# Layer 0's gated recurrence: both norms from one variance, gates from shifted inputs by scaled weights, gelu issued behind the square root

## The chip, the cores and the metric

The kernel runs on all 8 cores of one Trainium2 chip. Each core computes one sequence of the batch on its own. A core has a matrix engine (TensorE, PE), a vector engine (VectorE, DVE), an engine for activation functions (ScalarE, ACT), GpSimd (POOL) and a queue that issues transfers (SyncE, SP). The engines run their own instruction lists in order and wait for each other by semaphores. The time is that of the slowest core, in microseconds: the median of 3 runs of the kernel before is 409.05 us (408.93 to 409.73).

## The reference

A decoder of four layers over tokens of shape (8, 256, 128), each with self-attention (of some kind), cross-attention and a feed-forward part. The change touches only the first of the twelve parts, a gated recurrence with a gated MLP behind it:

```python
def rmsnorm(x, gamma):
    n = jnp.linalg.norm(x, axis=-1, keepdims=True)
    return x / n * (gamma / SCALE)                    # SCALE = 128 ** -0.5
def hawk(x, ...):
    u = x @ input_w.T
    gate, z = jnp.split(u, 2, axis=-1)
    z = causal_dwconv(z, conv_w, conv_b)              # 4 taps per channel
    fg = z @ gates_w.T + gates_b
    forget, inp = jnp.split(fg, 2, axis=-1)
    alpha = jnp.exp(-8.0 * softplus(forget_base) * sigmoid(forget))
    beta = jnp.sqrt(1.0 - alpha ** 2 + 1e-06)
    xs = beta * sigmoid(inp) * z
    h = scan(h = alpha * h + xs)
    return gelu(gate) * h @ output_w.T
def gated_mlp(x, ...):
    u = x @ grow_w.T
    gate, v = jnp.split(u, 2, axis=-1)
    return gelu(gate) * v @ shrink_w.T
# the part: x is already _layernorm(x), and its result is added to the stream
x = x + hawk(rmsnorm(x, hawk_norm_gamma), ...)
x = x + gated_mlp(rmsnorm(x, gmlp_norm_gamma), ...)
...
x = x + _L0_attn_ref(_layernorm(x, axis=-1), ...)
```

## The kernel before

Tokens are held turned: 128 channels on the partitions, 256 tokens along the free axis, so that a product of a 128x128 weight with the tokens is one fp32 matmul of 256 columns. The residual stream is X, the normed stream inside the first part is Y, a normed operand is XN. `banks` (PS) is the accumulator memory with eight banks; bank 4 (CENTRED) holds the centred tokens, bank 5 (VARIANCE) their variance, bank 7 takes throwaway products.

A norm goes through five helpers: `norm_centre` (a product with a centring matrix), `norm_square` on ScalarE, `norm_variance` (a product with a matrix of 1/128), `norm_invert` (Ln and Exp with a scale of -0.5 on ScalarE) and `norm_scale` on VectorE. `keep_warm` issues products of constants that nobody reads, to keep TensorE busy in a wait; they are called fillers in what follows and stand at line 363. `load_table` runs an activation on one scrap element, so that the table of the function named is loaded at that point if it isn't there; each of them that really switches shows an ACT_TABLE_LOAD.

The order of work on each engine is the order in which the code is written: there is no scheduler. Each engine has one function (`tensor` from line 1252, `scalar` from 1735, `vector` from 1971, `gpsimd` from 2454), and semaphores with absolute counts tie them together. SyncE issues all loads in one row at the start: columns, tokens, matrices, the weights of this part (line 1233), context tokens, and then the rest.

In the first part, before: the layer norm is applied to Y (line 1992, `norm_scale` 0), Y is squared again and normed to XN (`norm_scale` 1), which is the operand of the two input products (lines 1277 and 1279). VectorE copies the convolution's input into `hk_padded` (1997), three zeros ahead of it, and computes the four taps (2000 to 2009). Two gate products follow (1283, 1285), two sigmoids (1755, 1758), the decay (1763), its square (1767), one minus it (2014), Ln and Exp for the root (1770, 1772), the state (2016), the scan (2018), the product with the gate (2021) and the output product (1290). The gate's gelu (1752) is computed right after the input products. Then Y grows by the output (2023), is normed once more (`norm_scale` 2), and the gated MLP runs: four grow products (1296 to 1302), two gelus (1778, 1780), two multiplications (2028, 2031), two shrink products (1308, 1309), Y plus them (2033) and X plus Y (2035), upon which the next part centres X (368). GpSimd prepares the decay's rate meanwhile.

## Time and profile before

| | kernel before |
|---|---|
| median of 3 runs | 409.05 us (408.93 to 409.73) |
| the profiled execution | 409.51 us |
| its span on the slowest core (7) | 408.0 us |
| spans of the eight cores | 405.4 to 408.0 us |
| mean granted TensorE clock | 0.991 on core 7, 0.995 to 1.000 on the others |
| busy: PE, DVE, ACT, POOL | 90%, 43%, 42%, 8% |
| chain that ended last: PE, DVE, ACT, issue | 70%, 11%, 7%, 8% |

The span goes from the first instruction of a core to its last; the execution's time has 1.5 us more around it. TensorE's busy share counts the fillers. The granted clock is the share of 2.4 GHz that the chip allows TensorE; 0.50 is 1.2 GHz. In a timeline row the columns are the start in us from the span's begin, the busy time in us, the engine, the line, the operation, what it writes and from what, the sizes and the count, and in brackets how long the engine was idle ahead of it and who released it. "x2" for an fp32 matmul of this kernel is one product in the code.

### The profile page before, as it was taken

The page shows a single profiled execution, that of the slowest core. Times are in us where ns is not written, and L with a number is a line of the kernel's source. Part 1 is how long each engine was busy: PE and PEld are TensorE (multiplying, and loading weights), DVE is VectorE, ACT ScalarE, POOL GpSimd, SP SyncE. Part 2 cuts the span into 40 slices and gives each one's busy share as a digit, 9 for nine tenths or more (in the row PEclk, how much of TensorE's full clock was granted, in tenths as well). Part 3 has the DMA queues.
Part 4 walks back from the last instruction along what each step waited for, and adds up shares of the span by engine and source line. Part 5 has one row for each costly group of instructions (what it writes and reads, how often), then busy time and mean ns, then how long its engine had stood idle before and what let it go on. Part 6 is the DMA issues. An engine that isn't in the chain of part 4 may idle for free.

```text
span 408.0 us, 8933 instructions; the slowest of 8 cores (405.4 to 408.0 us)
## 1 busy us (share of the span) xinstructions
PE 365.8 (90%) x2982; PEld 254.8 (62%) x2982; DVE 174.0 (43%) x478; ACT 171.9 (42%) x392; POOL 32.2 (8%) x96
## 2 busy tenths in 40 slices
PE   1989998989998999998889889999999999888796
PEld 1777755667654476666557677877755476444574
DVE  1232383264366335921153232425266238665322
ACT  1545355363338332532641223216137434876231
POOL 0610100042011010000000000000010020100000
PEclk9999999999999999999999999789999999999999
DMA  7999930000000000000000000000000000000000
GB/s 180 321 288 206 346 132 2 2 2 2 0 2 2 2 0 2 2 2 0 2 1 2 0 2 2 0 2 1 2 1 2 2 2 2 2 2 4 1 2 13
DMA packets 4635, 15.65 MB, mean 38 GB/s; under 512 B 651, under 2 KB 2603, under 8 KB 3952
## 3 DMA queue, kind: packets, MB, share of 16 engines
q1 hardware_dynamic: 4592, 15.08, 13.0%
q8 instruction: 26, 0.43, 0.4%
q14 instruction: 17, 0.14, 0.1%
HBM read 14.95 MB, written 0.13 MB: 37 GB/s over the span
## 4 chain that ended last, share of the span: by engine, by line
PE 70%; DVE 11%; issue 8%; ACT 7%; DMA 1%; DVEq 1%; POOL 0%; ACTq 0%; SPq 0%; POOLq 0%
PE banks L363 12%; PE banks L450 7%; PE banks L744 4%; PE banks L634 4%; PE banks L544 3%; PE banks L375 3%; PE banks L758 2%; PE banks L779 2%; PE banks L368 2%; PE banks L627 2%; PE banks L1037 2%; PE banks L1090 2%; PE banks L1104 2%; DVE maxima L926 2%; DMA constants<-in_consts 1%
## 5 line engine op out<-in xcount | busy, mean ns | idle before, releaser
L363 PE MATMUL banks<-constants 128*128 128x256 bf16 x804 | 103.1, 278 | 0.4 <-ACT arena L1741 0.4
L363 PEld LDWEIGHTS banks<-constants 128*128 128x128 bf16 x804 | 79.3, 100 | 19.0 <-issue 3.3
L868 ACT ACTIVATE arena<-banks 128x512 f32<-128x512 f32 x80 | 44.8, 596 | 25.7 <-PE banks L661 21.9
L926 DVE TENSOR_REDUCE maxima<-banks 128x2 f32<-128x512 f32 x73 | 47.2, 686 | 16.7 <-PE banks L544 11.0
L544 PE MATMUL banks<-key_stacks,query_stacks 64*128 64x256 bf16 x192 | 34.4, 268 | 1.1 <-ACT query_stacks L513 0.8
L634 PE MATMUL banks<-query_stacks,key_stacks 64*128 64x256 bf16 x192 | 30.1, 266 | 4.6 <-ACT maxima_as_rows L853 2.5
L634 PEld LDWEIGHTS banks<-query_stacks,key_stacks 64*128 64x128 bf16 x192 | 14.3, 94 | 17.7 <-issue 17.4
L371 ACT ACTIVATE squared_tokens<-banks 128x256 f32<-128x256 f32 x14 | 5.4, 383 | 41.3 <-PE banks L368 41.3
L744 PE MATMUL banks<-arena,values_and_ones 128*32 128x256 f32 (+1 forms) x304 | 22.6, 381 | 0.0
L450 PE MATMUL banks<-query_parts,query_selectors 128*128 128x256 bf16 x144 | 20.6, 276 | 1.2 <-DVE query_parts L423 0.6
L513 ACT ACTIVATE query_stacks<-banks 128x512 bf16<-128x512 f32 (+1 forms) x26 | 13.4, 531 | 16.8 <-PE banks L450 16.4
L386 DVE TENSOR_TENSOR normed_tokens<-banks,inverse_deviation 128x256 f32<-128x256 f32 x12 | 5.1, 424 | 35.7 <-ACT inverse_deviation L381 35.7
L450 PE MATMUL banks<-key_parts,key_selectors 128*128 128x256 bf16 x144 | 19.2, 275 | 0.2
L661 PE MATMUL banks<-maxima_as_rows,minus_selectors 64*128 64x512 bf16 x64 | 19.2, 376 | 0.0
L513 ACT ACTIVATE key_stacks<-banks 128x256 bf16<-128x256 f32 (+1 forms) x22 | 9.9, 480 | 18.7 <-PE banks L450 18.6
L438 POOL TENSOR_TENSOR key_parts<-key_parts 128x256 f32<-128x256 f32 x6 | 3.7, 612 | 178.4 <-ACT key_parts L433 178.4
L450 PEld LDWEIGHTS banks<-query_parts,query_selectors 128*128 128x128 bf16 x144 | 12.0, 96 | 8.0 <-issue 6.2
L544 PEld LDWEIGHTS banks<-key_stacks,query_stacks 64*128 64x128 bf16 x192 | 12.1, 94 | 7.2 <-issue 5.9
L943 POOL TENSOR_TENSOR maxima<-maxima 128x8 f32<-128x8 f32 x38 | 7.6, 199 | 114.5 <-DVE maxima L926 91.6
L450 PEld LDWEIGHTS banks<-key_parts,key_selectors 128*128 128x128 bf16 x144 | 13.3, 96 | 4.6 <-issue 2.0
L357 ACT ACT_TABLE_LOAD x12 | 15.4, 1283 | 0.2
L954 DVE RECIPROCAL inverse_sums<-banks 128x8 f32<-128x8 f32 x24 | 5.0, 207 | 21.5 <-PE banks L779 21.0
(588 smaller groups left out, 621.0 us busy)
## 6 DMA issues: line engine op xcount, KB each, us to landing
weights<-in_w SPq DMA_DIRECT2D x2, 1378.0 KB, 28.9
weights<-in_w SPq DMA_DIRECT2D x1, 1636.0 KB, 20.3
weights<-in_w SPq DMA_DIRECT2D x1, 1635.5 KB, 14.6
alibi_offsets<-in_offsets SPq DMA_DIRECT2D x2, 512.0 KB
weights<-in_w SPq DMA_DIRECT2D x1, 962.0 KB, 25.8
weights<-in_w SPq DMA_DIRECT2D x1, 961.5 KB, 23.8
key_selectors<-in_kselect SPq DMA_DIRECT2D x1, 768.0 KB, 8.1
query_selectors<-in_qselect SPq DMA_DIRECT2D x1, 768.0 KB, 8.5
```

Source lines behind the costliest of these rows:

```text
L357: nc.scalar.activation(table_scrap[:, i:i + 1], C("one"), function)
L363: nc.tensor.matmul(PS[:, bank, 0:T], ONES16[:, 0:128], ONES16[:, 0:T], start=True, stop=True)
L368: nc.tensor.matmul(PS[:, CENTRED, 0:T], K("centre"), src, start=True, stop=True).then_inc(centred, 1)
L375: nc.tensor.matmul(PS[:, VARIANCE, 0:T], K("mean"), SQ[:, :], start=True, stop=True).then_inc(variance_ready, 1)
L450: last = nc.tensor.matmul(PS[:, bank, T * half:T * half + T], select[:, quarter, half, part, :], top16(parts[:, a % 2, part, :]), start=(p ...
L513: nc.scalar.activation(stack_at(slot)[:, part], PS[:, SLOTS[slot][3], part], ACT.Copy).then_inc(stacks_by_scalar, 1)
L544: return nc.tensor.matmul(out, queries[:, 128 * qt:128 * qt + 128], keys, start=first, stop=False, skip_group_check=True)
L634: nc.tensor.matmul(turned_bank(n)[:, T * kt + first_query:T * kt + T], keys[:, 128 * kt:128 * kt + 128], queries[:, first_query:T], start= ...
L661: return nc.tensor.matmul(turned_bank(n).rearrange("p (k t) -> p k t", k=TT), MINUS[rows, n % PER_GROUP, :], repeated(ROWS[rows, g % 2, :] ...
L744: last = nc.tensor.matmul(PS[32 * j:32 * j + 32, 6, first_query:T], VA[:, kt, n % HEADS, :], PT[:, n % 8, T * kt + first_query:T * kt + T] ...
L868: nc.scalar.activation(PT[:, n % 8, :], turned_bank(n), ACT.Exp, scale=scale).then_inc(heads_raised, 1)
L926: last = nc.vector.tensor_reduce(top, source.rearrange("p (q k) -> p q k", q=TT), AX.X, ALU.max)
```

## The change

Four things change in the first part, and the counts of all later norms fall by one, which changes nothing else.

- The norms: the first `norm_invert` takes a bias of zero instead of eps, and `norm_scale` 0 writes XN with the gain straight from the centred tokens. The layer norm's own factor is computed beside it (FIRST_LOG, FIRST_RSTD), and Y is written later, behind the convolution.
- The gates: VectorE multiplies the gate weights by each of the four taps ahead of the norm, once their load has landed. TensorE adds four products for each gate, with inputs that are shifted by one token each, to a product of the gate weights with the broadcast convolution bias. The convolution itself stays, for the state.
- ScalarE: the gate's gelu and its table load stand behind the root's Exp, and one further load of the Ln table behind them.
- The MLP: the second gelu's product is the second instead of the third, and the last addition adds the shrink products to X, to which Y has been added before.

The numbers of fillers change from 16 and 15 to 7, from 19 to 2, from 53 to 42 and from 8 to 4.

```diff
+        hk_scaled_gates = arena(3072, 4, 256)
+        FIRST_LOG, FIRST_RSTD = KEEP[:, 1, :], KEEP[:, 2, :]
...
@@ tensor
-                keep_warm(pe, 16, 7)
-                norm_variance(pe, 1)
-                keep_warm(pe, 15, 7)
                 pe.wait_ge(weights_loaded[0], 16 * WEIGHT_PARTS)
-                pe.wait_ge(normed, 2)
+                for gate in range(2):
+                    nc.tensor.matmul(PS[:, 1 + gate, 0:T], W("hk_gates", 128 * gate, 128), C("hk_cb").to_broadcast([128, T]),
+                                     start=True, stop=False)
+                keep_warm(pe, 7, 7)
+                pe.wait_ge(normed, 1)
...
-                keep_warm(pe, 19, 7)
-                pe.wait_ge(conv_step, 4)
-                nc.tensor.matmul(PS[:, 1, 0:T], W("hk_gates", 0, 128), hk_conv, start=True,
-                        stop=True).then_inc(product_ready, 1)
-                nc.tensor.matmul(PS[:, 2, 0:T], W("hk_gates", 128, 128), hk_conv, start=True,
-                        stop=True).then_inc(product_ready, 1)
-                keep_warm(pe, 53, 7)
+                keep_warm(pe, 2, 7)
+                pe.wait_ge(gates_scaled, 4)
+                pe.wait_ge(copied_by_vector, 1)
+                pe.wait_ge(gpsimd_ready, 1)
+                for gate in range(2):
+                    for k in range(4):
+                        last = nc.tensor.matmul(PS[:, 1 + gate, 0:T], hk_scaled_gates[:, k, 128 * gate:128 * gate + 128],
+                                                hk_padded[:, k:k + T], start=False, stop=(k == 3))
+                    last.then_inc(product_ready, 1)
+                keep_warm(pe, 42, 7)
...
@@ scalar
-                norm_invert(act, 0, C("eps"))
-                act.wait_ge(normed, 1)
-                norm_square(act, Y[:, :])
+                norm_invert(act, 0, C("zero"))
+                nc.scalar.activation(FIRST_LOG, PS[:, VARIANCE, 0:T], ACT.Ln, bias=C("eps")).then_inc(first_logged, 1)
+                act.wait_ge(first_logged, 1)
+                nc.scalar.activation(FIRST_RSTD, FIRST_LOG, ACT.Exp, scale=-0.5).then_inc(first_inverted, 1)
...
                 nc.scalar.activation(SQ[:, :], LOG[:, :], ACT.Exp, scale=0.5).then_inc(activation_ready, 1)
+                load_table(ACT.Gelu, 0)
+                act.wait_ge(product_ready, 2)
+                nc.scalar.activation(hk_gate, PS[:, 0, 0:T], ACT.Gelu).then_inc(activation_ready, 1)
+                load_table(ACT.Ln, 3)
                 act.wait_ge(inner_ready, 1)
...
@@ vector
+                dve.wait_ge(weights_loaded[0], 16 * WEIGHT_PARTS)
+                for k in range(4):
+                    nc.vector.tensor_scalar(hk_scaled_gates[:, k, :], W("hk_gates"), C("hk_cw", k), None,
+                                            ALU.mult).then_inc(gates_scaled, 1)
                 dve.wait_ge(residual_ready, 1)
-                norm_scale(dve, 0, PS[:, CENTRED, 0:T], Y[:, :])
-                dve.wait_ge(normed, 1)
-                norm_scale(dve, 1, Y[:, :], XN[:, :], gain=C("hk_g1"))
+                norm_scale(dve, 0, PS[:, CENTRED, 0:T], XN[:, :], gain=C("hk_g1"))
...
+                dve.wait_ge(first_inverted, 1)
+                nc.vector.tensor_tensor(Y[:, :], PS[:, CENTRED, 0:T], FIRST_RSTD, ALU.mult).then_inc(first_scaled, 1)
...
+                dve.wait_ge(activation_ready, 6)
                 nc.vector.tensor_tensor(hk_gate, hk_gate, hk_product, ALU.mult).then_inc(vector_ready, 1)
...
+                nc.vector.tensor_tensor(X[:, :], X[:, :], Y[:, :], ALU.add).then_inc(first_added, 1)
...
-                nc.vector.tensor_tensor(Y[:, :], Y[:, :], PS[:, 2, 0:T], ALU.add).then_inc(inner_ready, 1)
-                dve.wait_ge(inner_ready, 2)
-                nc.vector.tensor_tensor(X[:, :], X[:, :], Y[:, :], ALU.add).then_inc(residual_ready, 1)
+                dve.wait_ge(first_added, 1)
+                nc.vector.tensor_tensor(X[:, :], X[:, :], PS[:, 2, 0:T], ALU.add).then_inc(residual_ready, 1)
```

TensorE from the second variance product to the fillers behind the output product, before (L363 fillers, L375 variance, L1277 and L1279 input products, L1283 and L1285 gates, L1290 output product):

```order
L375 MATMUL banks<-squared_tokens,constants 128x256
L363 MATMUL banks<-constants 128x256 x15
L1277 MATMUL banks<-normed_tokens,weights 128x256
L1279 MATMUL banks<-normed_tokens,weights 128x256
L363 MATMUL banks<-constants 128x256 x19
L1283 MATMUL banks<-arena,weights 128x256
L1285 MATMUL banks<-arena,weights 128x256
L363 MATMUL banks<-constants 128x256 x53
L1290 MATMUL banks<-arena,weights 128x256
```

TensorE in the changed kernel, from the first and only variance product of the two norms (L380) to the output product (L1299; L368 fillers, L1275 and L1276 transposes of the context, L1279 bias products, L1283 and L1285 input products, L1293 gates):

```order
L1275 MATMUL banks<-constants,context_tokens 128x128
L1276 MATMUL banks<-constants,context_tokens 128x128
L1279 MATMUL banks<-columns,weights 128x256 x2
L368 MATMUL banks<-constants 128x256 x7
L1283 MATMUL banks<-normed_tokens,weights 128x256
L1285 MATMUL banks<-normed_tokens,weights 128x256
L368 MATMUL banks<-constants 128x256 x2
L1293 MATMUL banks<-arena 128x256 x8
L368 MATMUL banks<-constants 128x256 x42
L1299 MATMUL banks<-arena,weights 128x256
```

The second variance product with its 15 fillers is gone, the two bias products stand ahead of the input products, and eight products stand where two did.

ScalarE from the second norm's Ln to the root's Exp, before (L357 table loads, L1752 gelu, L1755 and L1758 sigmoids, L1763 decay, L1767 its square, L1770 and L1772 the root):

```order
L379 ACTIVATE log_variance<-banks,columns 128x256
L381 ACTIVATE inverse_deviation<-log_variance 128x256
L357 ACTIVATE table_scrap<-columns 128x1
L1752 ACTIVATE arena<-banks 128x256
L357 ACTIVATE table_scrap<-columns 128x1
L1755 ACTIVATE arena<-banks,columns 128x256
L1758 ACTIVATE arena<-banks,columns 128x256
L357 ACTIVATE table_scrap<-columns 128x1
L1763 ACTIVATE arena<-arena,lambdas 128x256
L357 ACTIVATE table_scrap<-columns 128x1
L1767 ACTIVATE arena<-arena 128x256
L1770 ACTIVATE log_variance<-arena,columns 128x256
```

ScalarE in the changed kernel, from the layer norm's own factor (L1754, L1756) to the gate's gelu (L1780) (L362 table loads, L1759 the context's copy, L1761 and L1764 sigmoids, L1769 decay, L1775 and L1777 the root):

```order
L1754 ACTIVATE kept<-banks,columns 128x256
L1756 ACTIVATE kept<-kept 128x256
L362 ACTIVATE table_scrap<-columns 128x1
L1759 ACTIVATE context<-banks 128x256
L1761 ACTIVATE arena<-banks,columns 128x256
L1764 ACTIVATE arena<-banks,columns 128x256
L362 ACTIVATE table_scrap<-columns 128x1
L1769 ACTIVATE arena<-arena,lambdas 128x256
L1772 ACTIVATE arena<-arena 128x256
L1775 ACTIVATE log_variance<-arena,columns 128x256
L1777 ACTIVATE squared_tokens<-log_variance 128x256
L362 ACTIVATE table_scrap<-columns 128x1
```

The gelu with its table load moved from ahead of the sigmoids to behind the root.

## Rows read from the trace of the kernel before

**Rows 1.** The list of cores: span and mean granted clock.
```profile
core 7: 408.0 us, clock 0.991
```

**Rows 2.** Timeline, core 7, norms: start, us, engine, line, operation.
```profile
12.27 0.67 PE L375 MATMUL banks<-squared_tokens,constants 128*128 128x256 f32 x2
...
14.13 0.42 DVE L386 TENSOR_TENSOR inner<-banks,inverse_deviation 128x256 f32<-128x256 f32 x1 [4.21 <-ACT inverse_deviation L381]
...
17.07 0.48 DVE L388 SCALAR_TENSOR_TENSOR normed_tokens<-inner,columns,inverse_deviation 128x256 f32<-128x256 f32 x1 [2.52 <-ACT inverse_deviation L381]
...
17.70 0.67 PE L1277 MATMUL banks<-normed_tokens,weights 128*128 128x256 f32 x2 [0.19 <-DVE normed_tokens L388]
```

**Rows 3.** Load of this layer's weights: issue in the timeline; size and landing time.
```profile
2.47 0.90 SPq L1233 DMA_DIRECT2D weights<-in_w  x2
...
weights<-in_w SPq DMA_DIRECT2D x2, 352.0 KB, 6.6
```

**Rows 4.** Timeline, core 7, gates and recurrence.
```profile
18.48 0.42 DVE L1997 COPY arena<-banks 128x256 f32<-128x256 f32 x1 [0.92 <-PE banks L1277]
...
22.34 5.95 PE L363 MATMUL banks<-constants 128*128 128x256 bf16 x53
...
22.60 0.47 ACT L1758 ACTIVATE arena<-banks,columns 128x256 f32<-128x256 f32 x1
...
23.10 1.28 ACT L357 ACT_TABLE_LOAD   x1
...
26.59 0.42 ACT L1772 ACTIVATE squared_tokens<-log_variance 128x256 f32<-128x256 f32 x1
...
28.44 0.42 DVE L2021 TENSOR_TENSOR arena<-arena 128x256 f32<-128x256 f32 x1
...
29.12 0.67 PE L1290 MATMUL banks<-arena,weights 128*128 128x256 f32 x2 [0.83 <-DVE arena L2021]
```

**Rows 5.** Timeline, core 7, gated MLP from its norm to the next centring.
```profile
30.97 0.67 PE L375 MATMUL banks<-squared_tokens,constants 128*128 128x256 f32 x2
...
32.74 1.28 ACT L357 ACT_TABLE_LOAD   x1
...
34.23 0.38 ACT L1778 ACTIVATE arena<-banks 128x256 f32<-128x256 f32 x1
...
34.78 0.42 DVE L2028 TENSOR_TENSOR arena<-arena,banks 128x256 f32<-128x256 f32 x1 [1.47 <-ACT arena L1778]
...
34.83 0.59 PE L1302 MATMUL banks<-normed_tokens,weights 128*128 128x256 f32 x2
...
35.09 0.38 ACT L1780 ACTIVATE arena<-banks 128x256 f32<-128x256 f32 x1 [0.48 <-PE banks L1300]
...
36.05 0.42 DVE L2031 TENSOR_TENSOR arena<-arena,banks 128x256 f32<-128x256 f32 x1 [0.84 <-ACT arena L1780]
...
36.72 0.67 PE L1308 MATMUL banks<-arena,weights 128*128 128x256 f32 x2 [0.43 <-DVE arena L2031]
...
37.66 1.25 PE L363 MATMUL banks<-constants 128*128 128x256 bf16 x10
...
37.93 0.42 DVE L2033 TENSOR_TENSOR inner<-inner,banks 128x256 f32<-128x256 f32 x1 [1.47 <-PE banks L1309]
...
39.03 0.67 PE L368 MATMUL banks<-residual,constants 128*128 128x256 f32 x2
```

**Rows 6.** Core 7: PE behind an idle piece; two stretches, PEclk third from end.
```profile
86.82 0.22 PE L1356 MATMUL banks<-ident,small_arena 128*45 128x128 bf16 x1 [1.53 <-DVE small_arena L2094]
...
83.50:87.00 3.50, 1.97 (x11) 1.33 (x9) 2.76 (x5) 2.99 (x9) 3.39 (x6) 1.00 0.01 2
...
261.00:267.50 6.50, 6.50 (x33) 5.17 (x33) 2.91 (x11) 0.93 (x3) 0.00 (x0) 0.50 0.00 0
```

**Rows 7.** Core 0: a stretch, PEclk third from the end.
```profile
261.50:264.50 3.00, 3.00 (x16) 2.11 (x14) 2.22 (x10) 0.42 (x1) 0.00 (x0) 0.50 0.00 0
```

**Rows 8.** Timeline, core 4: fillers at half clock.
```profile
10.60 1.48 PE L363 MATMUL banks<-constants 128*128 128x256 bf16 x6
```

160 lines of the change are left out of this document (80 added, 80 removed).

## The prediction

> **What bounds the kernel now.** I read the core list first, then the timeline of the slowest core from 12 to 39 us with the chain of waits beside it, then the granted clock in stretches, and last the DMA table. The slowest core needs 408.0 us at a mean granted clock of 0.991 [rows 1]. The layer that is changed lies between 8 and 39 us. The reader is to see in it one instruction at a time on the path, handed from engine to engine, and TensorE filling every wait with throwaway products (line 363). So busy shares tell nothing here. What counts is the time from the start of one link to the start of the next. Nothing later is tied to the clock on the wall except DMAs, and the weights for this layer land about 6.6 us after their issue at 2.47 us, near 9.5 us [rows 3]. A link that is saved here therefore moves all that follows.
>
> **Part 1, one norm instead of two.** Before, VectorE scales at 14.13, and then a square, a variance product, a logarithm, an exponential and a second scaling stand between it and the first weight product at 17.70 [rows 2]. Now the first scaling is of the form of the second: 0.48 us, and 0.15 us from its end to TensorE (17.07 + 0.48 to 17.70). The product starts at 14.13 + 0.48 + 0.15 = 14.76. Gain 2.94 us. TensorE is free by then if its clock is up. After the variance product at 12.27 come two transposes (to about 13.0), two bias products of a broadcast column (nearest rows: from the first shrink product at 36.72 to the fillers behind the second at 37.66 are 0.94, so 0.51 and then 0.43 [rows 5]; twice that at half clock) and seven fillers of 0.11, so it is done at about 14.7. At half clock six fillers take 1.48 [rows 8], and on cores where the clock rises that late TensorE holds the product back by up to 0.5. I take nothing for that and keep 0.5 for the range.
>
> The stalls that go leave other work late: the two bias products and VectorE's four scalings of the gate weights now wait for the weights' load. Behind VectorE's wait stands the norm's scaling, and all else waits for that. Landing near 9.5, plus four instructions of at most 0.48 (a 256-wide copy is 0.42 [rows 4], the dearest scaling 0.48 [rows 2]), makes 11.4 against a need at 14.1. Hidden by 2.7 us. ScalarE's two extra instructions (second reciprocal root, about 1.1) and the Sigmoid table lie in the time in which it would idle until the gates. VectorE's new product for the kept norm lies behind the convolution, where it waits for the gate anyway: nothing.
>
> **Part 2, gates without the convolution.** Before, from the copy at 18.48 to the second sigmoid at 22.60 are 4.12 us [rows 4]. Now: copy 0.42 and 0.15 to TensorE, then eight fp32 products. Seven intervals of 0.43 and one full product of 0.67 are 3.68, and 0.10 to ScalarE. Sum 4.35. This part thus loses 0.23: four vector steps go, but six products come, and ScalarE can use the second gate only after the eighth. The loss is bounded from both sides: 0 if the intervals overlap better than a pair does, 0.5 if each takes the 0.5 of the first interval. Together with part 1 the table load for Exp moves from 23.10 to 20.39, 2.71 us earlier.
>
> **Part 3, gelu behind the square root.** Square, one-minus, Ln and Exp keep their intervals. In the time frame of before, the last Exp ends at 26.59 + 0.42 = 27.01 [rows 4]. Then a Gelu table load stands on ScalarE, and from load to gelu is 34.23 - 32.74 = 1.49 us, the gelu 0.38, the hand-over to VectorE 0.17 (34.61 to 34.78) [rows 5]. The product with the gate starts at 29.05; the scan would allow it at 28.44. Loss 0.61. A load of 1.28 us was hidden before and now lies beside the scan, and what sticks out is this 0.61. A further switch back to Ln (1.5) is behind it, ahead of the next square; that square reads Y, which is complete only some 1.9 us after the gate product starts (0.68 to the output product's start, 0.78 to VectorE as from 17.70 to 18.48, 0.42), and gelu to that point leaves 0.6 over. Below, the term is 0 if the engine hands over earlier than the one row shows.
> The Trainium skill (ScalarE: Activation LUTs, What ACT_TABLE_LOAD costs) puts a switch at the 1283 ns load plus a drain of about 1380 ns, some 2.66 us. By that, the gelu would be 1.2 us later still and the whole change would be worth 1.2 us less; but here from the load's start to the next real activation is 1.49 us, so the sum goes by the row.
>
> **Part 4, the gated MLP.** The second gelu gets its product one place earlier, and the value products come third and fourth. The fourth product starts at 34.83 and ends at 35.42 as before. The second multiplication started at 36.05, which is 0.6 us after that end, where others need 0.1 [rows 5]. I can't name what holds it. If it was the second gelu (35.09 + 0.38 = 35.47, now 0.4 earlier), up to 0.5 comes back; if it is the product, nothing does. I take 0.25.
>
> **Part 5, the last addition.** One of two 0.42 us additions goes: the interval from 37.93 to 39.03 would shrink by 0.53. But ten fillers, unchanged in number, start at 37.66 and leave TensorE free only at about 38.78 [rows 5]. So 0.25.
>
> **Sum at full clock:** 2.71 - 0.61 + 0.25 + 0.25 = 2.6 us.
>
> **Part 6, the clock.** After the gates TensorE issues 42 fillers where there were 53. In before they begin at 22.34, last 5.95 and the output product follows at 29.12 [rows 4], 0.83 us idle. Now the gate products end near 19.6, 42 fillers of 0.11 reach to 24.3, and the output product comes at 29.12 - 2.10 = 27.0. TensorE is idle for 2.7 us in one piece. The longest piece I find in the trace is 1.53 us, before 86.82, in a stretch with 1.97 us busy of 3.5, and the clock stays at 1.00 there [rows 6]. But a fall does exist: at 261 us, behind a stretch of very small products (33 columns), it goes to 0.50, which is 1.2 GHz, and on core 7 stays there beyond 267 [rows 6], on core 0 for 3 us and a little more [rows 7]. The new gap is emptier than either, so I expect a fall on most cores, in the gap or soon behind it.
> Price, by rows at half clock (a filler 0.21 instead of 0.11 by [rows 8], an fp32 product 0.86 instead of 0.43): the output product loses 0.43, the eleven fillers ahead of the variance product 1.1; that product started 1.85 us after the output product (29.12 to 30.97 [rows 4, 5]) and now gets TensorE after 3.2. If the clock comes back after some 3 us, 1.0 to 1.4 remain. I take 1.1, since the time is that of the slowest of eight cores, and not every core will fall.
> The Trainium skill (TensorE: Matmul & The Clock Gate, Part 1) says the gate knows two levels and that recent activity alone keeps the higher one. Idleness would then cost what the stretch at 261 us shows; the trace agrees that only 1.00 and 0.50 occur.
>
> **Total:** 2.6 - 1.1 = 1.5 us. The profiled execution took 409.51 (span 408.0), so its like would be 408.0. The runs' median, 409.05, is 0.46 below it, as core 7 had the long low stretch here. 409.05 - 1.5 rounds to 407.5.
>
> **Rivals.**
> A, the forecast, 407.5: gap of 2.7 us, half clock for some 3 us on the slowest core. For it: the fall at 261 with TensorE never idle. Against: no idle gap in the trace made one. Chance 0.52; its own range 406.8 to 408.2.
> B, the clock holds: 409.05 - 2.6 = 406.4. For it: 1.97 busy of 3.5 is borne [rows 6]. Chance 0.36.
> C, parts of the gain are not there: the clock rises late at the start (0.5), the eight products go at 0.5 each (0.3), parts 4 and 5 bring nothing (0.5), and the fall costs its full 1.4. That leaves about 0, 409.0. Chance 0.07.
> D, slower: the low clock that the gap sets off lasts as on core 7 at 261, near 7 us, through the variance product (0.86) and the fifteen fillers ahead of the MLP (3.2), where the norm that they cover needs 2.49 (12.27 to 14.76). With the 1.35 from before that is 1.35 + 4.06 - 2.49 = 2.9, already more than 2.6. With the four grow products, the shrink pair and ten fillers at half clock it would be 2.9 + 1.7 + 0.9 + 1.0 = 6.5, so 413. It decides from about 6.7 us of low clock behind the output product on; just beyond that point the time is 409 to 410. Chance 0.05.
>
> **Numbers.** Predicted 407.5. B lies at 406.4 with some 0.5 of its own either way, so the low end is 405.9; the high end, 408.8, takes in A and most of C. About 0.2% (0.8 us) is what this measurement can tell from no change. Faster by more than that: B and nearly all of A, 0.87. Within: C, 0.08. Slower: 0.05.
>
> **What would show it.** The first weight product 0.63 after the norm's scaling, with no TensorE work between. The second sigmoid 4.3 to 4.4 us after the copy. The gate product released by ScalarE's gelu, not the scan, 0.6 late. The output product 2.1 us earlier than 29.12, and ahead of it 2.6 to 2.8 us of idle TensorE with the granted clock at 0.50 in or behind it on most cores. The centring product for the next layer 2.6 earlier on a core without a fall, about 1.5 on one with it. Wrong makes it a clock of 1.00 on all cores from 24 to 34 us (then B), a table load that takes 2.7, or a product held back beyond 14.8.

## The result and the profile after

The changed kernel takes 408.38 us (median of 20 runs), the kernel before 409.10 us in the same session. The ratio of the two is 0.9981, 95% interval 0.9973 to 0.9989: a gain of 0.8 us, between 0.45 and 1.1. The prediction was 407.5 us, a gain of 1.5. A few runs, here two of over 427 us, in which all four cores of one die ran at a mean clock of 0.89 to 0.92, are in no ratio of this text.

The list of cores of the changed kernel, four of its eight rows (core, span, mean granted clock):

```profile
core 0: 403.4 us, clock 0.996
core 1: 405.8 us, clock 0.987
...
core 4: 406.0 us, clock 0.987
...
core 6: 402.4 us, clock 0.996
```

The answer to [rows 1]: the slowest core went from 408.0 to 406.0 us, and its clock fell from 0.991 to 0.987. The best core here gained much more than the slowest. That is the result in short: the layer became about 3 us shorter, and two thirds of that went back to the clock on the core that counts.

The timeline of core 6 of the changed kernel, which kept its clock (start, us, engine, line, operation; in brackets the idle time ahead and who ended it):

```profile
9.19 1.14 DVE L2003 TENSOR_SCALAR arena<-weights,columns 128x256 f32<-128x256 f32 x4 [0.85 <-DMA weights<-in_w]
...
12.12 1.03 PE L1279 MATMUL banks<-columns,weights 128*128 128x256 f32 x4
...
13.26 0.48 DVE L393 SCALAR_TENSOR_TENSOR normed_tokens<-banks,columns,inverse_deviation 128x256 f32<-128x256 f32 x1 [2.93 <-ACT inverse_deviation L386]
...
13.89 0.67 PE L1283 MATMUL banks<-normed_tokens,weights 128*128 128x256 f32 x2
...
14.66 0.42 DVE L2008 COPY arena<-banks 128x256 f32<-128x256 f32 x1 [0.92 <-PE banks L1283]
...
15.34 3.69 PE L1293 MATMUL banks<-arena 128*128 128x256 f32 x16
...
19.13 0.47 ACT L1764 ACTIVATE arena<-banks,columns 128x256 f32<-128x256 f32 x1 [1.25 <-PE banks L1293]
...
23.55 1.28 ACT L362 ACT_TABLE_LOAD   x1
...
24.17 0.69 DVE L2032 TENSOR_TENSOR_SCAN arena<-arena 128x256 f32<-128x256 f32 x1
...
24.96 0.37 ACT L1780 ACTIVATE arena<-banks 128x256 f32<-128x256 f32 x1
...
25.43 0.42 DVE L2036 TENSOR_TENSOR arena<-arena 128x256 f32<-128x256 f32 x1 [0.57 <-ACT arena L1780]
26.11 0.67 PE L1299 MATMUL banks<-arena,weights 128*128 128x256 f32 x2 [2.49 <-DVE arena L2036]
```

The reader is to see: the weights' four scalings are done at 10.3, long before they are needed (on core 5, the latest, at 12.37, ahead of a norm's scaling at 14.62); the norm's scaling at 13.26 is followed by the first weight product 0.63 later; eight products take 3.69; the product with the gate is released by the gelu and no longer by the scan; and TensorE stands idle for 2.49 us ahead of the output product. Now the same place on core 4, the slowest:

```profile
26.68 1.16 PE L1299 MATMUL banks<-arena,weights 128*128 128x256 f32 x2 [2.49 <-DVE arena L2036]
...
27.64 2.55 PE L368 MATMUL banks<-constants 128*128 128x256 bf16 x11
...
29.98 0.67 PE L380 MATMUL banks<-squared_tokens,constants 128*128 128x256 f32 x2
```

Cores 2, 3, 5 and 7 had a longer idle piece, 2.77 or 2.78 us (experiment 10 says why), and kept their clock; core 2:

```profile
27.88 0.67 PE L1299 MATMUL banks<-arena,weights 128*128 128x256 f32 x2 [2.77 <-DVE arena L2036]
```

And two stretches of core 4, once behind the gap and once in layer 2 (length, then busy time and count of PE, PEld, DVE, ACT, POOL; PEclk is third from the end):

```profile
27.00:30.00 3.00, 3.00 (x14) 2.01 (x14) 0.84 (x2) 0.82 (x3) 0.00 (x0) 0.50 1.08 255
...
262.00:265.50 3.50, 3.50 (x18) 2.44 (x17) 2.20 (x10) 0.93 (x3) 0.00 (x0) 0.50 0.00 0
```

The output product takes 1.16 instead of 0.67, eleven fillers 2.55 instead of 1.36, at a granted clock of 0.50, which is 1.2 GHz. What TensorE did before the first fall: 42 fillers, and then nothing for 2.49 us. The low stretch runs from about 26.8 to 30.2, so it begins just behind the start of the output product. Only cores 1 and 4 of the profiled execution have it, and both also have the long form of a second fall, near 259 us. They are the two cores whose stretch from the first square to the first weight product is the longest (4.16 and 4.06, at most 3.75 on the others); whether that has to do with it was not tested.

To split the time, I cut the layer at instructions that exist in both kernels. Starts to starts, core 0 of either kernel (on both, the six fillers ahead of the first variance product take 1.49, which is half speed by their duration, though the column of the granted clock shows 1.00 there; neither has a fall in the layer), and core 4 of the changed kernel:

```
                                        before   after   gain   forecast   after, core 4
first square -> first weight product     6.79     3.75   3.04     2.94        4.06
-> table load for Exp                    5.39     5.73  -0.34    -0.23        5.66
-> output product                        6.02     6.48  -0.46    -0.61        6.48
-> first grow product                    4.34     4.40  -0.06     0           5.79
-> first shrink product                  3.27     2.75   0.52     0.25        2.75
-> centring for the next part            2.31     2.03   0.28     0.25        2.03
sum                                     28.12    25.15   2.97     2.60       26.77
```

The sum of the rows is good to 0.01 or 0.02. The first row differs from core to core, 5.96 to 6.96 before and 3.34 to 4.16 after, 2.87 shorter in the mean of eight cores. All rows below it together are 0.06 longer than before. A fall costs 5.79 - 4.40 = 1.39 us on the core that has it. Behind the layer, the stretch from that centring to the centring ahead of the small products of layer 2 is 0.3 shorter too (208.54 to 208.81 before on the eight cores, 208.27 to 208.34 after), of which more below.

The second fall exists in both kernels and was in [rows 6, 7]. In every profiled execution (but those with fillers put there) it has one of three forms, read off the stretch between the two centring products around it: none (19.95 us), short (20.87 to 20.91), long (22.52 to 22.55). In the short form the granted clock is at 0.50 for 3.4 us, in the long one for 6.8. The long one costs 1.65 more than the short one, the short one 0.94 more than none. In the profiled execution of before one core of eight had the long form, in that of after six.

A second view, over all timed runs, takes the mean span of the cores with the same mean clock. A clock near 0.995 is one short fall in the whole span:

```
kernel       cores at 0.995: mean span   share of cores at 0.992 or lower   clock of the slowest core
before       406.24 (202 of 392)         27%                                0.991 or 0.992 in 38 of 49 runs
after        403.31 (22 of 144)          84%                                0.987 in 18 of 18 runs
```

At equal clock the change is worth 2.9 us, as the stretches say. A mean clock of 0.992 tells of one low stretch more than 0.995, be it at the gap or at the long second fall; 0.987 tells of both. The time is that of the slowest of eight cores, and in every run of after that core had lost both at the gap and, by its mean clock, at a long second fall.

### The profile page after: what moved, and what is told of

It is laid out like the page before. It is cut to its first block, busy times and chain, and to the rows that moved or that the text cites. A ratio compares the mean times of both kernels' runs of the same rounds, so it can differ in the third digit from the quotient of the medians.

```text
span 406.0 us, 8855 instructions; the slowest of 8 cores (402.4 to 406.0 us)
## 1 busy us (share of the span) xinstructions
PE 364.5 (90%) x2940; PEld 253.7 (62%) x2940; DVE 175.1 (43%) x482; ACT 172.5 (42%) x392; POOL 32.0 (8%) x96
## 4 chain that ended last, share of the span: by engine, by line
PE 74%; DVE 9%; issue 8%; ACT 6%; DMA 1%; DVEq 1%; ACTq 0%; SPq 0%; POOL 0%; POOLq 0%
PE banks L368 13%; PE banks L455 8%; PE banks L639 4%; PE banks L749 4%; PE banks L549 3%; PE banks L380 2%; PE banks L763 2%; PE banks L784 2%; PE banks L373 2%; PE banks L632 2%; PE banks L1042 2%; PE banks L1109 2%; DVE maxima L931 2%; PE banks L666 1%; PE banks L1027 1%
## 5 line engine op out<-in xcount | busy, mean ns | idle before, releaser
L368 PE MATMUL banks<-constants 128*128 128x256 bf16 x748 | 98.5, 281 | 0.4 <-ACT arena L1750 0.4
L368 PEld LDWEIGHTS banks<-constants 128*128 128x128 bf16 x748 | 74.5, 101 | 19.3 <-issue 3.5
```

The costliest lines, as they stand in the source:

```text
L368: nc.tensor.matmul(PS[:, bank, 0:T], ONES16[:, 0:128], ONES16[:, 0:T], start=True, stop=True)
```

## The experiments

All ratios are to the kernel before, measured on the same chip beside it. Where two variants are set side by side, it is by these ratios; their runs were partly on different chips. My theory was that the 2.5 us of idle TensorE ahead of the output product lowers the clock, and that the rest of the change works as in the sum. The rivals were that the fall belongs to something else (the sparse products of layer 2, or an accident of the cores), or that a part of the change does not bring what it should.

**1. Fill the gap.** In the changed kernel:

```diff
-                keep_warm(pe, 42, 7)
+                keep_warm(pe, 62, 7)
```

> The changed kernel with 62 fillers instead of 42 ahead of the output product, so that its 2.49 us of idle TensorE shrink to about 0.35. Theory (clock): the gap lets the granted clock fall to 0.50 at 26 us on some cores, which costs them 1.65 us (from the first square to the next part's centring 26.8 against 25.1 us), and the slowest core is one of them. Filled, no core falls there, the stretch is 25.1 to 25.3 on all eight, and the time is 0.8 to 1.6 below that of the changed kernel: ratio to before 0.994 to 0.9965. Rival (the change simply gains less): fillers bring nothing, ratio 0.998, or they hold the output product back and it is slower.

Measured: 406.79 us (406.39 to 408.48), ratio 0.9944 (0.9928 to 0.9961). The timeline of TensorE, core 4 of this variant:

```profile
20.80 6.93 PE L368 MATMUL banks<-constants 128*128 128x256 bf16 x62
28.03 0.67 PE L1299 MATMUL banks<-arena,weights 128*128 128x256 f32 x2 [0.31 <-DVE arena L2036]
28.54 1.36 PE L368 MATMUL banks<-constants 128*128 128x256 bf16 x11
```

No core of the profile falls there: from output product to grow product it is 4.40 or 4.41. The cores at 0.995 have a mean span of 403.33, the same as after's 403.31; only more of them are there (23 of 48). So twenty throwaway products bring 1.5 us, and they bring it by the clock alone. Of the 2.9 us at equal clock 2.3 arrive; what is missing goes with the second fall, as 25 of 48 cores still have 0.992 or less, against 55 of 168 of before beside them.

**2. Make the same gap in the kernel before.**

```diff
-                keep_warm(pe, 53, 7)
+                keep_warm(pe, 38, 7)
```

> The kernel before with 38 fillers instead of 53 ahead of the output product, so 2.5 us of idle TensorE at 26.6 instead of 0.83 and nothing else. Theory (clock): the granted clock falls to 0.50 in or behind that gap on some cores, for some 3.5 us, as in the changed kernel; the slowest core has it together with the long fall at 261 us and needs 1.65 us more: 410.8, ratio 1.004. Rival (fewer fillers are neutral, the fall in the changed kernel has another cause): 409.2, ratio 1.000.

Measured: 410.93 us, ratio 1.0047 (1.0030 to 1.0064). The list of cores of this variant:

```profile
core 2: 408.2 us, clock 0.987
core 3: 406.9 us, clock 0.995
core 4: 406.1 us, clock 0.996
core 5: 409.9 us, clock 0.987
```

And TensorE on its core 0:

```profile
29.96 0.67 PE L1290 MATMUL banks<-arena,weights 128*128 128x256 f32 x2 [2.46 <-DVE arena L2021]
30.47 2.30 PE L363 MATMUL banks<-constants 128*128 128x256 bf16 x11
32.57 1.06 PE L375 MATMUL banks<-squared_tokens,constants 128*128 128x256 f32 x2
```

Nothing of the change is in this kernel, only 2.46 us of idle time, and the clock falls on seven of eight cores, all but core 3. On core 0 it falls behind the output product, whose 0.67 is full speed; the fillers and the variance product pay. On each of the seven the low stretch lasts 3.4 us. The price is 5.45 to 5.79 against 4.33 in the stretch to the grow product, 1.1 to 1.5. Experiments 1 and 2 together settle the cause: with the gap the fall comes in either kernel, and without the gap it doesn't occur. They don't settle on which cores it comes: core 3 here kept its clock with 2.47 us idle, and four cores of the changed kernel did so with 2.77 or more.

**3. The second fall.** The output products of layer 2's gated attention have 33 columns; a function issues them in four blocks. In the kernel before, four fillers were put between the blocks:

```diff
                 block_outputs(pe, 0)
+                keep_warm(pe, 4, 4)
                 block_outputs(pe, 1)
+                keep_warm(pe, 4, 4)
                 block_outputs(pe, 2)
+                keep_warm(pe, 4, 4)
                 block_outputs(pe, 3).then_inc(product_ready, 1)
```

> The kernel before with 12 fillers more between the small products (33 columns) of the gated attention of layer 2, which stand on TensorE's path and add 12 times 0.11 = 1.3 us. Theory (clock): the second fall, at 261 us, comes from that sparse stretch; with the fillers it vanishes on most cores. It costs a core 0.94 when short and 2.6 when long, and the slowest core has it long, so the time falls by 1.3 (407.8, ratio 0.997). Rival (the fall has nothing to do with how sparse the stretch is): the clock falls there as before and the time is 410.4, ratio 1.003.

Measured: 410.22 us, ratio 1.0014 (1.0001 to 1.0028), so slower. The stretch from 258 to 262 us on core 4 of this variant:

```profile
258.00:262.00 4.00, 4.00 (x40) 3.79 (x38) 1.05 (x3) 0.67 (x2) 0.00 (x0) 1.00 0.00 0
```

And of core 4 of experiment 1's variant, which has no fillers there and a short fall:

```profile
258.00:262.00 4.00, 4.00 (x31) 3.51 (x31) 1.48 (x7) 0.59 (x2) 0.00 (x0) 0.80 0.00 0
```

The fillers do keep the clock, on five of eight cores. But they lie on the path and cost more than a short fall, 406.34 at full clock against 405.33 of before, and where the clock falls nevertheless, it falls for the long time. Since the slowest core decides, fewer falls on the others bring nothing. The 0.997 that the theory gave was missed.

**4. The same in the changed kernel, without and with the filled gap.**

> The changed kernel with the same 12 fillers at the small products, gap of 2.49 us left in. Theory: the second fall is gone, the first stays on some cores, so against the kernel before with these fillers the gain is 2.9 less 1.65 on the slowest core: 1.3, ratio to the plain kernel before 0.994. Rival (the gain at full clock is only 0.8): 0.8 below the kernel before with these fillers.

> The changed kernel with 62 fillers ahead of the output product and the 12 fillers at the small products: no sparse stretch in either place. Theory: no fall on any core, mean clock near 1.00, the whole gain at full clock shows: 2.7 to 2.9 below the kernel before with the 12 fillers, about 405, ratio 0.990. Rival (the gain at full clock is only 0.8): 0.8 below it, about 407.

Measured: 409.62 us, ratio 1.0008 (0.9987 to 1.0029), and 407.58 us, ratio 0.9944 (0.9922 to 0.9966). With the gap left open, four of eight cores fall at 26 to 31 us though all but one hold their clock in layer 2: the fall at the gap comes without one in layer 2. With the gap filled, the fillers in layer 2 add nothing (0.9944 both times), where 0.990 was expected. This repair is dropped.

**5. The gelu back at its early place.** The changed kernel with a filled gap (56 fillers):

```diff
+                load_table(ACT.Gelu, 0)
+                act.wait_ge(product_ready, 2)
+                nc.scalar.activation(hk_gate, PS[:, 0, 0:T], ACT.Gelu).then_inc(activation_ready, 1)
                 load_table(ACT.Sigmoid, 1)
                 act.wait_ge(tiles_transposed, 2)
...
                 nc.scalar.activation(SQ[:, :], LOG[:, :], ACT.Exp, scale=0.5).then_inc(activation_ready, 1)
-                load_table(ACT.Gelu, 0)
-                act.wait_ge(product_ready, 2)
-                nc.scalar.activation(hk_gate, PS[:, 0, 0:T], ACT.Gelu).then_inc(activation_ready, 1)
-                load_table(ACT.Ln, 3)
```

> The changed kernel with the gap filled (as e1), and the gate's gelu with its table load back ahead of the Sigmoid table, so that nothing is loaded between the root and the gate product; 56 fillers, as the wait is shorter. Theory: behind the root the gelu's load held the gate product for 0.57 us beyond the scan (prediction 0.61); ahead of the sigmoids it lies in ScalarE's wait for the gate products, which ends at about 17.4 to 18.0, while Gelu load, gelu, Sigmoid load take until about 17.9 and the context's copy 0.4 more. So the stretch from the first square to the centring falls by 0.2 to 0.5 and the time by as much against e1. Rival: the table loads ahead of the sigmoids now end last, sigmoids start 0.5 late, nothing is won or 0.3 lost.

Measured: 406.53 us, ratio 0.9953 (0.9941 to 0.9965), against 0.9944 of experiment 1. VectorE on core 4:

```profile
25.24 0.69 DVE L2031 TENSOR_TENSOR_SCAN arena<-arena 128x256 f32<-128x256 f32 x1
26.10 0.42 DVE L2035 TENSOR_TENSOR arena<-arena 128x256 f32<-128x256 f32 x1 [0.17 <-DVE arena L2031]
```

The gate product is released by the scan again, and from table load to output product it is 6.09 instead of 6.49 (6.36 on cores 3 and 7, which meet the memset of experiment 10): 0.4 gained where it was expected. But the stretch from the next centring to that of layer 2 is 208.71 to 208.85 on all eight cores instead of 208.3, and the 0.4 is gone. A delay has come at another place instead; experiment 9 looks at such shifts.

**6. Gates from the convolved input.** Experiment 1 with two gate products behind the taps, and neither scaled weights nor bias products (the fillers ahead of the input products are 15 and those behind them 19 here; the 62 stay):

```diff
-                pe.wait_ge(gates_scaled, 4)
...
-                for gate in range(2):
-                    for k in range(4):
-                        last = nc.tensor.matmul(PS[:, 1 + gate, 0:T], hk_scaled_gates[:, k, 128 * gate:128 * gate + 128],
-                                                hk_padded[:, k:k + T], start=False, stop=(k == 3))
-                    last.then_inc(product_ready, 1)
+                pe.wait_ge(conv_step, 4)
+                for gate in range(2):
+                    nc.tensor.matmul(PS[:, 1 + gate, 0:T], W("hk_gates", 128 * gate, 128), hk_conv, start=True,
+                                     stop=True).then_inc(product_ready, 1)
```

> The changed kernel with the gap filled (as e1), but the gates again as two products of the convolved input, without scaled weights and bias products. Theory (prediction, part 2): eight products take 0.23 more than four vector steps and two products, so the second sigmoid comes 0.2 earlier than in e1 and the time is 0.2 below e1, ratio to before about 0.994. Rival: the shifted inputs are worth something (0.3 to 1 us), and the time is above e1 by that.

Measured: 406.17 us, ratio 0.9936 (0.9922 to 0.9950). From first weight product to table load 5.39 instead of 5.73: the 0.34 that the change lost here comes back. But on all eight cores the stretch from first grow to first shrink product is 3.05 instead of 2.75, so that from the first weight product to the centring the mean of the cores is 21.46 against 21.37 of experiment 1: the layer behind the norm is no shorter, and the ratio lies within the other's interval. Two rows of core 4 show a further loss:

```profile
15.43 0.42 DVE L1997 COPY arena<-banks 128x256 f32<-128x256 f32 x1 [0.92 <-PE banks L1280]
...
22.56 0.92 DVE L2017 TENSOR_SCALAR arena<-arena 128x256 f32<-128x256 f32 x1 [2.00 <-ACT arena L1765]
```

The one-minus, 0.29 us in before, takes 0.92 here, and 0.29 to 0.37 on the other cores. Experiment 10 is on that.

**7. Only the norm and the MLP.** Experiments 5 and 6 together, 56 fillers.

> The changed kernel with the gap filled, convolution gates as in e6 and the gelu early as in e5: of the change only the one variance for both norms and the MLP's order and last addition are left. With the gelu ahead of the sigmoids and the gates at 2.9 us after the copy, ScalarE's two loads have room. Theory: 0.2 plus 0.5 below e1, from the first square to the centring about 24.6, ratio to before 0.993. Rival: the three parts need each other, and without the other two the norm's gain is lost in a wait: ratio 0.996 or above.

Measured: 406.08 us (405.58 to 406.25), ratio 0.9934 (0.9922 to 0.9946); cores at 0.995 have a mean span of 402.87, 0.46 below experiment 1. From the first weight product to the centring the mean of the cores is 21.07, 0.3 below experiment 1. So of the four edits the gates and the late gelu cost 0.3 to 0.5 us together, and the norm and the MLP carry the whole gain.

**8. Only the MLP, in the kernel before.** The eight fillers behind the grow products are four here, as in the changed kernel.

```diff
+                nc.tensor.matmul(PS[:, 0, 0:T], W("hk_grow", 128, 128), XN[:, :], start=True,
+                        stop=True).then_inc(product_ready, 1)
                 nc.tensor.matmul(PS[:, 3, 0:T], W("hk_grow", 256, 128), XN[:, :], start=True,
                         stop=True).then_inc(product_ready, 1)
-                nc.tensor.matmul(PS[:, 0, 0:T], W("hk_grow", 128, 128), XN[:, :], start=True,
-                        stop=True).then_inc(product_ready, 1)
...
-                act.wait_ge(product_ready, 8)
+                act.wait_ge(product_ready, 7)
                 nc.scalar.activation(hk_grown1, PS[:, 0, 0:T], ACT.Gelu).then_inc(activation_ready, 1)
...
+                nc.vector.tensor_tensor(X[:, :], X[:, :], Y[:, :], ALU.add).then_inc(inner_ready, 1)
                 norm_scale(dve, 2, Y[:, :], XN[:, :], gain=C("hk_g2"))
...
-                nc.vector.tensor_tensor(Y[:, :], Y[:, :], PS[:, 2, 0:T], ALU.add).then_inc(inner_ready, 1)
                 dve.wait_ge(inner_ready, 2)
-                nc.vector.tensor_tensor(X[:, :], X[:, :], Y[:, :], ALU.add).then_inc(residual_ready, 1)
+                nc.vector.tensor_tensor(X[:, :], X[:, :], PS[:, 2, 0:T], ALU.add).then_inc(residual_ready, 1)
```

> The kernel before with parts 4 and 5 alone: second gelu's product second, last addition on X. My theory: about 0.45 back at the second multiplication and 0.2 to 0.25 at the last addition, so first-to-last of the MLP 0.6 to 0.7 shorter; no new idle piece, so no fall of the clock ahead of the output product on any core. Ratio to before 0.9983 (0.9978 to 0.9988). If the second multiplication was held by the product and not by the gelu: 0.2, ratio 0.9994.

Measured: 407.81 us, ratio 0.9956 (0.9941 to 0.9971), 1.8 us and thus 1.1 more than the 0.7 expected, and outside the range that was expected. VectorE on core 3:

```profile
35.48 0.42 DVE L2029 TENSOR_TENSOR arena<-arena,banks 128x256 f32<-128x256 f32 x1 [1.79 <-ACT arena L1780]
36.06 0.42 DVE L2032 TENSOR_TENSOR arena<-arena,banks 128x256 f32<-128x256 f32 x1 [0.17 <-issue]
```

Grow to shrink product is 2.91 instead of 3.27, shrink to centring 2.03 instead of 2.31: 0.64, as expected. The rest isn't in the layer. At 0.995 the mean span is 1.15 below before's, and only 2 of 48 cores had a clock of 0.992 or less, against 22 of 80 of before in the same session. So the long second fall was rare here. Why, I can't say; nothing of this edit touches TensorE near 260 us but the moment at which it comes there.

**9. Eight tiny memsets on VectorE.** Experiment 1 and, ahead of the four scalings, where VectorE idles, memsets of one column each of a scrap tile:

```diff
+                for column in range(8):
+                    nc.vector.memset(SCRAP8[:, column:column + 1], 0.0)
                 dve.wait_ge(weights_loaded[0], 16 * WEIGHT_PARTS)
```

> The changed kernel with 62 fillers ahead of the output product, and eight one-column memsets on VectorE into a scrap tile ahead of the four scalings, where VectorE has idle time. If the delays of 0.35 to 0.46 us that VectorE shows at single instructions hang on the place of the instruction in its stream, one of them moves to the path or away from it, and the stretch between the centring for part two and the one at the end of layer 1 changes from 208.3 by 0.3 to 0.5; time between 406.6 and 407.3. If not: that stretch stays 208.3 within 0.05 and the ratio is that of the same kernel without memsets, 0.994.

Measured: 406.28 us, ratio 0.9928 (0.9915 to 0.9941). VectorE on core 0 of this variant:

```profile
24.68 0.43 DVE L2033 TENSOR_TENSOR arena<-arena,squared_tokens 128x256 f32<-128x256 f32 x1 [1.21 <-ACT squared_tokens L1778]
25.61 0.69 DVE L2035 TENSOR_TENSOR_SCAN arena<-arena 128x256 f32<-128x256 f32 x1 [0.51 <-DVE arena L2033]
26.48 0.43 DVE L2039 TENSOR_TENSOR arena<-arena 128x256 f32<-128x256 f32 x1 [0.17 <-ACT arena L1781]
```

The scan starts 0.93 after its predecessor, where it is 0.53 in after (23.64 to 24.17 on core 6) and in experiment 1; it is not on the path there, since the gelu is as late. And the later stretch is 207.95 to 208.22 instead of the 208.32 to 208.37 of experiment 1. Work that nobody waits for has put a delay of 0.4 us on one instruction and taken 0.3 out of a later stretch, on all eight cores alike. The theory in the expectation holds as far as that; the total moved by no more than the intervals tell. The same kind of row stands in before at line 2229, in layer 1, core 0 of before:

```profile
222.69 0.42 DVE L2229 TENSOR_TENSOR arena<-arena,banks 128x256 f32<-128x256 f32 x1 [0.93 <-ACT arena L1867]
```

On core 0 of after the same instruction waits 0.35 less:

```profile
220.74 0.42 DVE L2245 TENSOR_TENSOR arena<-arena,banks 128x256 f32<-128x256 f32 x1 [0.58 <-ACT arena L1876]
```

These two rows read the same on all eight cores of their kernels. What stalls VectorE at these places isn't shown by any run. That added instructions in VectorE's own list shift it is.

**10. GpSimd's memset.** Where the one-minus is slow, GpSimd works beside it; core 2 of the changed kernel:

```profile
23.07 0.98 POOL L2519 MEMSET values_and_ones<- 128x32 f32 x2 [0.18 <-POOL weights L2512]
...
23.62 0.57 DVE L2028 TENSOR_SCALAR arena<-arena 128x256 f32<-128x256 f32 x1 [1.87 <-ACT arena L1772]
```

The second of the two memsets, 0.71 long, ends at 24.05. On cores 2, 3, 5 and 7 the one-minus meets it and takes 0.57 or 0.58, and load to output product is 6.77 instead of 6.48; on the others it starts after the memset's end and takes 0.29. In before they did not meet; GpSimd and VectorE on its core 0:

```profile
20.77 0.98 POOL L2503 MEMSET values_and_ones<- 128x32 f32 x2 [0.18 <-POOL weights L2496]
...
24.76 0.29 DVE L2014 TENSOR_SCALAR arena<-arena 128x256 f32<-128x256 f32 x1 [2.00 <-ACT arena L1767]
```

The 24 one-minuses of all variants up to here and of the next that take 0.35 or more end 0.14 to 0.16 behind the end of GpSimd's memsets, however long they took. The order matters. On core 6 of experiment 1 the one-minus starts at 21.76, behind the short first memset's start and ahead of the second's, and there it is the memsets that take longer, 1.05 instead of 0.98:

```profile
21.65 1.05 POOL L2519 MEMSET values_and_ones<- 128x32 f32 x2 [0.18 <-POOL weights L2512]
21.76 0.29 DVE L2028 TENSOR_SCALAR arena<-arena 128x256 f32<-128x256 f32 x1 [2.00 <-ACT arena L1772]
```

The memsets were then moved to the start, where GpSimd waits for 7 us, in a variant that is experiment 7 with 6 instead of 10 fillers behind the shrink products and 58 instead of 56 ahead of the output product. First that variant without the move:

> The variant with one variance, the old gates, the early gelu and the new MLP, with 58 instead of 56 fillers ahead of the output product and 6 instead of 10 behind the shrink products. Behind the ten fillers TensorE comes free 0.15 later than the last addition would allow: 0.15 less, ratio 0.9930. If four fillers less let the clock fall there (0.5 us idle then), slower by 1 or more, ratio 0.996 or above.

Measured: 406.35 us (404.16 to 406.55), ratio 0.9917 (0.9897 to 0.9937), mean span 402.28 at 0.995. The tail of its core 0:

```profile
35.49 0.82 PE L368 MATMUL banks<-constants 128*128 128x256 bf16 x6
35.83 0.42 DVE L2039 TENSOR_TENSOR residual<-residual,banks 128x256 f32<-128x256 f32 x1 [1.53 <-PE banks L1311]
36.40 0.67 PE L373 MATMUL banks<-residual,constants 128*128 128x256 f32 x2
```

The ten fillers had held the centring back by 0.19 (1.84 now, 2.03 with ten). Then the memsets:

```diff
                 nc.gpsimd.memset(hk_padded[:, 0:3], 0.0).then_inc(gpsimd_ready, 1)
+                pool.wait_ge(gpsimd_ready, 1)
+                for i, (padding, value) in enumerate(((VA[:, :, :, HD:HD + 1], 1.0), (VA[:, :, :, HD + 1:32], 0.0))):
...
+                    nc.gpsimd.memset(padding, value).then_inc(values_padded, 1)
...
                 assert steps[0] == PREPARED
-                pool.wait_ge(gpsimd_ready, 1)
-                for i, (padding, value) in enumerate(((VA[:, :, :, HD:HD + 1], 1.0), (VA[:, :, :, HD + 1:32], 0.0))):
...
-                    nc.gpsimd.memset(padding, value).then_inc(values_padded, 1)
```

> The best variant so far (one variance, old gates, early gelu, new MLP, 58 and 6 fillers) with GpSimd's two large memsets of the values' padding moved from behind its preparation to the start, where it idles for 7 us. In the changed kernel VectorE's one-minus took 0.57 instead of 0.29 on the four cores on which it met the second of these memsets, and 0.90 on one core of this variant's sibling; on the others the memset had ended before. If the memset is the cause: one-minus at 0.29 on all eight cores and load-to-output-product at 6.09 to 6.16 on all eight (now 6.70 on two); cores of the same clock 0.1 to 0.2 shorter in the mean, ratio to before 0.991. If something else holds VectorE there: 0.57 or more again on some cores.

Measured: 405.17 us (404.49 to 405.58), ratio 0.9895 (0.9881 to 0.9909), the best median of all: by the ratios 4.3 us below before, where the changed kernel is 0.8 below. Its interval overlaps that of the variant without the move. GpSimd and VectorE on core 0:

```profile
1.29 0.98 POOL L2465 MEMSET values_and_ones<- 128x32 f32 x2
...
22.86 0.29 DVE L2016 TENSOR_SCALAR arena<-arena 128x256 f32<-128x256 f32 x1 [2.00 <-ACT arena L1768]
```

The one-minus takes 0.29 on all eight cores, and load to output product is 6.09 on all eight, where two had 6.70 and 6.72. That settles the memset as the cause of the slow one-minus. It isn't shown to be the cause of the 1.2 us by which the medians of the last two variants differ: the mean span at 0.995 is 402.48, not lower than 402.28 (0.1 to 0.2 less had been expected), and what differs is that 4 of 40 cores instead of 12 of 48 were at 0.992. How often the long second fall comes again decides, and it again isn't explained.

The Trainium skill (SBUF — State Buffer, SBUF: two separate sides) says that VectorE in its faster modes and GpSimd share a pair of ports, and that the one that starts second is blocked for the whole instruction of the other. By that the one-minus, which starts at 23.62 beside a memset that ends near 24.05, should end shortly behind it; the trace agrees, with an end at 24.19, and in the rows of experiment 1's core 6 VectorE started ahead of the longer memset, and that one was held instead.

## Why the prediction was half right

The direction held, the time came out within the range, and the gap lowered the clock as forecast; the size of the gain did not hold. Point by point, in the order of the prediction.

- Part 1, the norm: forecast 2.94, measured 3.04 on cores of like start. The hidden load was hidden: on core 6 the four scalings are done at 10.33, and the norm's scaling behind them starts at 13.26. The scalings took 0.29 each, below the bound of 0.48. The product was held back by up to 0.3 where TensorE's early products were slow (0.93 from scaling to product on core 1 instead of 0.63), as the range allowed; in experiment 1 it was up to 0.5.
- Part 2, the gates: forecast -0.23, measured -0.34. The eight products took 3.69 (forecast 3.68). Off was the hand-over from the copy to TensorE, 0.68 from start to start instead of 0.57.
- Part 3, the gelu: forecast -0.61, measured -0.46. From table load to gelu it was 1.41 and from there to the gate product 0.47, where [rows 5] had 1.49 and 0.55. The Trainium skill's 2.66 us for a switch (ScalarE: Activation LUTs, What ACT_TABLE_LOAD costs) would have made this term 1.8, an estimate; the trace disagrees, with 1.41 from load to gelu.
- Not foreseen here: on four cores the step lost 0.29 more, since the one-minus, three microseconds earlier than before, met GpSimd's memset. I had asked what stands on each path, but not what the moved instructions run beside. The slowest core, 4, isn't one of the four.
- Part 4: forecast 0.25, measured 0.52. I had said that I could name no holder of the second multiplication. Experiment 8, with the same edit, has 0.36, and experiments 6, 7 and 10 have 3.05 instead of 2.75 in this stretch with the same MLP. Among the variants of the changed kernel these are the ones without the four scalings in VectorE's list; experiment 5, with the scalings and the early gelu, has 2.75. So 0.3 of this row goes with edits elsewhere and isn't owed to the gelu's order; by what way isn't shown, and how much the order itself brings stays open.
- Part 5: forecast 0.25, measured 0.28. The ten fillers do hold the centring back; with six it is 0.47.
- The sum at full clock: forecast 2.6, measured 2.97 in the layer and 2.9 over the span at equal clock.
- Part 6, the clock, is the step that failed in size. The gap was 2.49 on four cores and 2.77 or 2.78 on the other four (forecast 2.7), and the fall came on two of the first four, just behind the output product's start, to 0.50, for 3.4 us. Its price on a core was 1.39, at the upper end of the bounds of 1.0 to 1.4. But the term of 1.1 stood for the slowest of eight cores, and that was wrong on its own premise. I had lowered the price because not every core falls. The slowest core isn't a mean one: it is the one that fell here and has the long second fall too. It was at 0.987 in all 18 runs, where before's was at 0.991 or 0.992 in 38 of 49. Measured, the clock took 2.9 - 0.8 = 2.1 us where 1.1 was forecast. Filling the gap gave 1.5 of it back (experiment 1; 1.39 per core by the rows). The 0.6 left over I put down to the long second fall, which more cores have than in before; that last part is a subtraction and was not tested by itself.
- "On most cores" was wrong for the profiled execution: two of eight, and seven of eight in experiment 2 with the same gap. Over all runs, 54 of 144 cores had both falls, by their mean clock.

Of the rivals, B (the clock holds) was one filler count away: experiment 1 shows it at 406.79, where I had put 406.4. D, a low clock of 7 us behind the output product, occurred in no profiled execution; the long form exists, but only near 260 us.

## What to carry to other kernels

When a change shortens the path, everything that was tuned to fill the waits has to be counted again: here twenty fillers too few gave half of the gain back, and four too many at another place cost 0.2. Where the slowest of several cores sets the time, price a fall of the clock at its full cost on top of the worst that a core has already, since some core will have both. And when a stretch moves in time against another engine, look at what that engine does just then, even if nobody waits for it: a memset on GpSimd made a VectorE instruction on the path two to three times as long, and moving it into idle time cost nothing that the runs show.

## What the runs showed of the hardware

- The clock fell to 0.50 with 2.46 to 2.50 us of idle TensorE, on two, four and seven of eight cores in three programs, for 3.4 us each time. It did not on six cores of the same programs with 2.47 to 2.49 us idle, nor on five with 2.76 to 2.78, nor on any core of a profiled execution in which 0.30 to 1.17 us were idle there. It fell during the gap (core 4 of experiment 4's first variant, at 26.2 ahead of an output product at 26.60), at the next product or behind it.
- The fall near 260 us occurs with TensorE busy throughout, and in three forms (none, 3.4 us, 6.8 us) that cost 0, 0.94 and 2.6 us. The share of cores at 0.992 or lower, 4% (experiment 8) to 60% (experiment 5) in variants without the gap, changed with edits 230 us earlier. No run says why.
- VectorE has delays of 0.35 to 0.4 us at single instructions that are the same on all cores and move when instructions are added that nobody waits for.
- VectorE's one-minus of 0.29 took 0.35 to 0.92 when it started during the longer of GpSimd's two memsets, and ended 0.14 to 0.16 behind it; it took 0.29 on all cores once the memset was gone.
